# Edge codes numbered source tile by place, and count evictions in runs of 20 adjacent values

## The diff under test

A code was five-in-group times 25 plus source tile; it becomes source tile times 5 plus five-in-group. Codes of edges outside the group, which were clamped to -1 and 127, are now marked by adding 10,000 where the square of the distance from the group's middle is over 4. The codes are made around zero and shifted by 2 when they are copied out of PSUM. A quad's 500 columns in PSUM are then ordered group, tile, destination, and the eviction reads runs of 5 and writes, for each source tile, the quad's 20 destinations, which lie side by side in the count tile; before, it read in order and wrote every value 125 values from the last.

```diff
+    MIDDLE = GROUP // 2
+    OUTSIDE = 10000.0
...
+        outside = flat[:, W5:2 * W5]
...
             for t in range(GTILES):
                 ins = e.tensor_scalar(code_f[0:125, t * WINDOW:(t + 1) * WINDOW], dest_i[0:125, t * WINDOW:(t + 1) * WINDOW],
-                                      g5_f[0:125, t:t + 1], float(NT), ALU.subtract, ALU.mult)
+                                      g5_f[0:125, t:t + 1], float(MIDDLE), ALU.subtract, ALU.subtract)
...
-            e.tensor_tensor(code_f[0:125, :], code_f[0:125, :], tile_i[0:125, :], ALU.add).then_inc(*vector.up())
-            e.wait_ge(*vector.now())
-            e.tensor_scalar(code_f[0:125, :], code_f[0:125, :], -1.0, float(P - 1), ALU.max, ALU.min).then_inc(codes_made, 1)
+            e.tensor_tensor(outside[0:125, :], code_f[0:125, :], code_f[0:125, :], ALU.mult).then_inc(*vector.up())
+            e.scalar_tensor_tensor(out=code_f[0:125, :], in0=tile_i[0:125, :], scalar=float(GROUP), in1=code_f[0:125, :],
+                                   op0=ALU.mult, op1=ALU.add).then_inc(*vector.up())
+            e.wait_ge(*vector.now())
+            e.tensor_scalar(outside[0:125, :], outside[0:125, :], float(MIDDLE * MIDDLE), OUTSIDE, ALU.is_gt, ALU.mult).then_inc(*vector.up())
+            e.wait_ge(*vector.now())
+            e.scalar_tensor_tensor(out=code_f[0:125, :], in0=outside[0:125, :], scalar=1.0, in1=code_f[0:125, :],
+                                   op0=ALU.mult, op1=ALU.add).then_inc(codes_made, 1)
...
-                        e.tensor_copy(to[:, t0 * 125:(t0 + tn) * 125, r], ps[:, n % 4, 0:tn * 125]).then_inc(turned_taken, 1)
+                        shift = float(MIDDLE) if to is codeT else 0.0
+                        e.tensor_scalar(to[:, t0 * 125:(t0 + tn) * 125, r], ps[:, n % 4, 0:tn * 125], shift, None, ALU.add).then_inc(turned_taken, 1)
...
-            for k, bound in enumerate((0.0, float(GC))):
+            for k, bound in enumerate((float(-MIDDLE), float(GC - MIDDLE))):
...
-                by_place = strips[:, slot, 0:NT * SROWS].rearrange("p (a j) -> p j a", j=SROWS)
+                counts = counts_of(slot)
...
-                    e.activation(by_place[:, q0 * GROUP:(q0 + qn) * GROUP, :],
-                                 ps[:, QUAD_BANKS[n % 3], 0:qn * GC].rearrange("p (j a) -> p j a", a=NT), ACT.Copy).then_inc(quad_copied, 1)
+                    e.activation(counts[:, :, q0 * GROUP:(q0 + qn) * GROUP].rearrange("p a (k j) -> p a k j", j=GROUP),
+                                 ps[:, QUAD_BANKS[n % 3], 0:qn * GC].rearrange("p (k a j) -> p a k j", a=NT, j=GROUP), ACT.Copy).then_inc(quad_copied, 1)
```

## What the kernel has to compute

```python
def hypergraph_conv(x, src, he, W, b):
    xw = x @ W.T
    deg_n, deg_e = segment_sum(ones, src), segment_sum(ones, he)
    edge_feat = b_inv[:, None] * segment_sum(xw[src], he)
    out = d_inv[:, None] * segment_sum(edge_feat[he], src)
    return out + b
...
x = x + gnn(layernorm(x), W1, b1, W2, b2, prelu_a, (src, dst))
x = x + moe(layernorm(x), gate_w, gate_b, W1, b1, W2, b2)   # top 2 of 8 experts, GELU between
```

## Where the time went without the edit

| | |
|---|---|
| Median of 3 runs | 1439.92 us |
| Profiled execution, span | 1438.74 us, 1436.9 us |
| TensorE matmul, busy | 1056.3 us (74%) |
| VectorE, busy | 646.1 us (45%) |
| ScalarE, busy | 642.7 us (45%) |
| 340 to 440 us: TensorE, VectorE, ScalarE busy | 74.48, 49.16, 99.02 us |
| 340 to 440 us: granted TensorE clock | 0.81 |

### Its profile

How to read it: one execution, slowest core, us unless ns; L and a number is a source line. 1 busy time by engine, 2 the same in 40 slices (tenths; PEclk the granted TensorE clock), 3 DMA queues, 4 the chain that set the end, 5 groups by cost and what they waited for, 6 DMA issues and landing times. The chain is left out here.

```text
span 1436.9 us, 21799 instructions
## 1 busy us (share of the span) xinstructions
PE 1056.3 (74%) x8386; PEld 811.7 (56%) x8386; DVE 646.1 (45%) x1548; ACT 642.7 (45%) x767; POOL 260.7 (18%) x276
## 2 busy tenths in 40 slices
PE   3246777777777765899999998977877439999800
PEld 3135667776766762444699993544444327777500
DVE  6765444544444520232320000456555656666532
ACT  0285999999999960000022200224334313333200
POOL 0330000000000000000000000254555542222175
PEclk9997988879888877999999998978877669999955
DMA  7711222222222223333456643344432222222143
GB/s 236 191 40 69 95 90 91 90 91 90 90 90 91 93 109 119 120 120 117 158 198 235 230 145 118 114 142 133 127 113 80 96 91 82 80 81 81 60 148 116
DMA packets 95304, 167.40 MB, mean 116 GB/s; under 512 B 7499, under 2 KB 75883, under 8 KB 94943
## 3 DMA queue, kind: packets, MB, share of 16 engines
q1 hardware_dynamic: 79049, 131.82, 26.3%
q0 software_dynamic: 11200, 29.20, 6.8%
q10 hardware_dynamic: 4950, 4.93, 1.2%
HBM read 102.34 MB, written 66.90 MB: 118 GB/s over the span
## 5 line engine op out<-in xcount | busy, mean ns | idle before, releaser
L1139 ACT ACTIVATE region<-ps 128x500 f16<-128x500 f32 (+1 forms) x175 | 363.8, 2312 | 40.9 <-PE ps L1295 40.9
L1312 PE MATMUL ps<-region 128*125 128x256 f16 x2500 | 328.1, 287 | 0.0
L1373 PE MATMUL ps<-blocks,ef 125*128 125x512 f16 (+2 forms) x1400 | 296.8, 376 | 27.6 <-DMA blocks<-counts_dst_side 25.0
L1312 PEld LDWEIGHTS ps<-region 128*125 128x125 f16 x2500 | 292.2, 146 | 0.1
L1373 PEld LDWEIGHTS ps<-blocks,ef 125*128 125x128 f16 x1400 | 144.1, 104 | 175.5 <-issue 52.0
L1295 PE MATMUL ps<-blocks 128*128 128x125 f16 x1250 | 117.7, 243 | 34.0 <-DVE blocks L810 24.1
L530 POOL DMA_DIRECT2D stage<-L_ffn_W x2 | 1.6, 792 | 720.8 <-ACT stage L1173 720.8
L807 DVE TENSOR_TENSOR blocks<-edge_cols,iota_h 128x1000 f16<-128x1000 f16 (+1 forms) x175 | 109.1, 623 | 49.7 <-PE ps L1295 49.3
L1116 ACT ACTIVATE region<-ps 125x896 f16<-125x896 f16 (+1 forms) x100 | 121.1, 1211 | 3.3 <-PE ps L1307 3.3
L1164 ACT ACTIVATE stT<-ps 128x512 f32<-128x512 f32 (+2 forms) x14 | 7.7, 552 | 252.9 <-PE ps L1373 252.9
L1295 PEld LDWEIGHTS ps<-blocks 128*128 128x128 f16 x1250 | 95.0, 109 | 42.3 <-DVE blocks L810 37.0
(11 more groups left out here) (222 smaller groups left out, 1222.5 us busy)
## 6 DMA issues: line engine op xcount, KB each, us to landing
ounts_src_side_then_rows<-region SPq DMA_DIRECT2D x25, 781.2 KB, 4.8
counts_dst_side<-region SPq DMA_DIRECT2D x25, 781.2 KB
region<-ounts_src_side_then_rows SPq DMA_DIRECT2D x25, 781.2 KB, 5.5
blocks<-counts_dst_side SPq DMA_DIRECT2D x10, 1625.0 KB
blocks<-counts_dst_side SPq DMA_DIRECT2D x10, 1500.0 KB
stage<-L_ffn_W SPq DMA_DIRECT2D x16, 512.0 KB, 4.0
stage<-L_ffn_W POOLq DMA_DIRECT2D x16, 512.0 KB, 4.3
expert_rows<-ef SPq DMA_DIRECT2D x56, 128.0 KB, 1.7
```

The source lines that it names most:

```text
L1139: e.activation(by_place[:, q0 * GROUP:(q0 + qn) * GROUP, :], ps[:, QUAD_BANKS[n % 3], 0:qn * GC].rearrange("p (j a) -> p j a", a=NT), ACT. ...
L1312: ins = e.matmul(ps[0:SROWS, bank, 0:D], counts[:, a, :], feat[:, a, part * D:(part + 1) * D], start=a == 0 and part == 0, stop=a == NT - ...
L1373: ins = e.matmul(ps[:, 2 * (g % 2) + fb, 0:w], ef[0:SROWS, s, part * D + fb * P:part * D + (fb + 1) * P], blocks[0:SROWS, h % 3, s - s0, 0 ...
```

## Forecast, written ahead of the run

The prediction took ScalarE to bound the strips, with TensorE next. From 1440 us it took 112 for 23 strips and 3 for the first two, added 3 for setup: 1328, raised to 1332 us for the clock; range 1298 to 1372.

## Measured

Faster: a run takes 11.7% less time than it did.

The changed kernel took 1270.57 us (median of 4 runs, 1267.47 to 1272.59) where the kernel before, run beside it, took 1440.04 us: a ratio of 0.8826, 95% interval 0.8815 to 0.8837. That is 169.5 us less, about one and a half times the 108 us forecast, and outside the range of 1298 to 1372 us. The profiled execution took 1270.97 us, its span is 1269.2 us.

A forecast was written before the change was run, and what follows sets the result against it.

The forecast's parts named there:

- The bound and its cause: Strip building, about 125 to 525 us: ScalarE has no idle time; its evictions are dear because values are written singly.
- The new price of an eviction: ScalarE's eviction of 500 values, written in runs of 20: about 0.7 us, between 0.5 and 1.0.
- TensorE comes next: In the strips, once ScalarE is faster: TensorE needs 11 to 12 us a strip at the full clock.
- the setup costs more: Before the strips: two more passes over the codes, about 1.5 us each, 3 us together.
- the length of a strip: Each of 23 strips: 12.6 us, saving 4.9 us a strip, 112 us in all.
- TensorE's pace: TensorE per strip: products at 0.88 us for eight, count matmuls at most 0.62, turns and degree sums 2.5; 11 to 12 us.
- the waits: In each strip: waits between three engines now nearly even lift TensorE's 11 to 12 us to 12.6 us.
- ScalarE's own load: ScalarE per strip: six evictions at 0.7 us, four turned at 1.0 to 1.2, about 1 us small; about 10 us.
- The first two strips: The start of strip building: about 3 us saved in these two strips together.
- a clock that may not hold: Added to the whole time in case the clock falls: a little, from 1328 to 1332 us.
- 1.81 us for an eviction back to back: ScalarE's old evictions of 500 in the strips: four back to back took 7.23 us, read as 1.81 us each.
- The forecast's strongest rival: ScalarE's evictions: the reordering walk itself costs 1.81 us, PSUM runs of five included; no gain, 1443 us; slower given 0.03.

## Afterwards

### Why the prediction was wrong

The main cause of the measured 169.5 us: ScalarE's evictions of 500 counts cost 2.1 us apiece because they wrote half-precision values one by one, 250 bytes apart, and in 400 us (125 to 525) of the stage that builds the 25 strips of counts ScalarE was idle for only 4 us. Written in runs of 20 they cost 0.5 us from their start to the next instruction's, ScalarE fell to 72% busy, and a strip went from 17.5 us to the 10.4 us that TensorE needs for its matmuls at the full clock. With the codes left as they were and only the order of the walk changed, the kernel took 1268 us; with the new codes and the old order of writes, 1444 us.

Right, point by point:

- The bound and its cause. ScalarE set the strips, and the price was in the writes, as forecast.
- The new price of an eviction: 0.7 us was forecast, with 0.5 to 1.0 as its span; it took 0.61 us, 0.50 to the next start. The Trainium skill's page "ScalarE: Activation LUTs", section "What ACT_TABLE_LOAD costs", gives 186 ns plus 0.833 ns a value for such an instruction and an overlap of about 93 ns between two; for 500 values that is an estimate of 0.60 us and 0.51 back to back, and the trace agrees with its 0.61 and 0.50 (0.46 to 0.49 for evictions in runs of 20 or contiguous, timed alone).
- That TensorE comes next, and that the setup costs more: the two extra passes and the rest of the new codes delayed the first count matmul by 2.1 us where 3 were forecast (62.5 us against 60.4). In a second pair of profiles it came 3.6 us later than in the kernel with only the order of the walk changed (63.7 against 60.1).

Wrong was the length of a strip, 12.6 us forecast and 10.42 measured. That 2.2 us too much, 23 times, makes 50 of the 61 us by which the forecast was off. Two terms of it failed, TensorE's pace (1.5 us) and the waits (0.7), and with them the load of ScalarE that stood behind the waits:

- TensorE's pace: 11 to 12 us a strip, 11.9 by its own terms, against 10.4. For the 50 products a strip the forecast took the distance between starts, 0.88 us for eight, and that was right. For the 50 count matmuls it took the row's duration, 0.62 us for eight, as a bound, although the next row started 0.46 us later: 3.9 us against 2.9. Transposes and degree sums were put at 2.5 us without a row to show it, and are 2.0.
- The waits: the step from TensorE's 11 to 12 us to 12.6, "waits between three engines now nearly even", was not there. TensorE had no gap at all. Even with every quad (four groups, 500 counts) evicted twice, which takes ScalarE to 95% busy, TensorE stayed without a gap, a strip at 10.42 us and the kernel at 1273.7 us, while 25 more transposes a strip, 1.4 us, made a strip 11.87 us and came out as 34.6 us in the whole, nearly in full. That it is the depth of the buffers (four one-hots, three PSUM banks, two strips) that keeps the engines apart is likely, but no run made them shallower.
- ScalarE's own load, about 10 us a strip, against 7.5 measured (72% of 10.42). It was what made the engines look nearly even. Six evictions of 500 at 0.5 us instead of 0.7 make 1.2 us of the difference. Another 0.7 to 1.5 come from the four evictions of the turned tiles, which the forecast priced at 1.0 to 1.2 us from rows in which each followed an eviction with scattered writes; without these the unchanged instruction took 0.80 us instead of 1.18.

The first two strips and the weights behind them gained 10 us (from 61.6 us between the first count matmul and the third strip's to 51.6), where 3 were forecast. Together: 7.0 us in each of 23 strips is 162, plus 10, minus 2.1 us of setup, makes 170 us, the measured gain. The 4 us that the forecast added for a clock that may not hold were not needed either: it was 1.00 through all of the strips from 120 us on.

One number in the forecast was misread without harm to its sum: 1.81 us for an eviction back to back came from a row of the timeline that joins four evictions into 7.23 us. One of the four is the strip's last, of 125 values; in the trace the two of 500 that stand behind another one hold ScalarE for 2.19 and 2.15 us to the next start. Alone, the old walk took 2.13 us from start to start.

The forecast's strongest rival, that reading PSUM in a reordering walk costs as much as the scattered writes did, fell: reading PSUM 100 bytes apart while writing runs of 20 took 0.49 us, reading in order 0.47.

### What to carry to other kernels

When an eviction has to reorder, let the walk follow the destination so that neighbours are written together, and let the reading side jump; try that walk before renumbering data, for here it gave the whole gain with two changed statements, 3.1 us better than the renumbering. Two half-precision neighbours written together from an even place were enough to bring the price from 2.18 to 0.48 us. When the engine that sets a stage gets much faster, take the new length from the next engine's start-to-start distances at the full clock, and look for a gap on it before adding anything for waits: here there was none, with ScalarE at 95% too. Buffers shallower than these were not tried. Look also at what follows a slow instruction on its own engine: part of its neighbour's mean may come with the slow one, and go with it (1184 and 799 ns here).

### What the runs showed of the hardware

- Writes of ScalarE to SBUF, 500 values from PSUM, start to start: half-precision contiguous 0.46 us; singles 2, 4 and 8 values apart 0.56, 1.10 and 2.21; singles 125 and 126 apart 2.13 and 2.18; pairs 126 apart 0.48 from even places and 1.36 from odd ones; runs of 5 at 125 apart 0.57. Single-precision singles 320 bytes apart took 0.84 us, pairs 0.47. The Trainium skill's page "Advanced Engine Details and Errata", section "SBUF Cachelines", speaks of lines of 16 bytes and says "Need at least two hits on a cacheline to absorb SRAM access latency". The runs agree in that a neighbour written with it takes most of the price away; they differ where singles 8 bytes apart, two to a line, still cost 1.10 us, and where odd pairs 252 bytes apart cost 1.36, though, by their addresses, three in four of them lie within one line. Why is open.
- VectorE's comparison of two half-precision operands is held up while GpSimd adds two tiles: 5.87 us instead of 0.68, beside an addition of 5.40 us, with its end 0.54 us after the addition's; with the degree sums on GpSimd the kernel took 1347.4 us instead of 1267.5. The Trainium skill's page "SBUF — State Buffer", section "Who interferes with whom", says that a VectorE instruction with two SBUF inputs contends with a GpSimd instruction that reads SBUF. The trace agrees.
- The granted clock was lower in the kernel in which TensorE had gaps. There it was 1.00 from 300 to 309 us, and 0.50, the lower level of 1.2 GHz, from 312 to 318 us, after TensorE had waited 2.06 us for ScalarE up to 309.4 us; over 340 to 440 us it was 0.81. With TensorE busy throughout, in the changed kernel, it stayed at 1.00, the 2.4 GHz level, from 120 to 360 us. How much of the gain that is was not measured apart; in the kernel before TensorE waited for ScalarE at either level, 2.06 us up to 309.4 us at 1.00 and 1.62 us up to 314.3 us at 0.50.
